# Counting the router's scores in two parts, with the turn of the rows between them

## The chip, the cores and the metric

The kernel runs on one core of one Trainium2 chip. The metric is the device time of one execution in microseconds (us), lower is better. TensorE, VectorE, ScalarE, GpSimd and SyncE each run their own queue in program order and meet at semaphores; in the rows they are PE (PEld: its weight loads), DVE, ACT, POOL and SP (SPq: the queue from which SyncE issues its DMAs). TensorE writes its results to PSUM; the other tiles lie in SBUF.

## The reference, cut to what matters

```python
x = x + attention(layernorm(x))      # 8 batches of 512 rows x 256; 16 heads of 16; sigmoid weights, divided by their sum
x = x + ffn(layernorm(x))
def ffn(x):                          # per batch
    scores = x @ w_router
    top_idx = top_k(scores, 384)     # 0.75 of 512 rows
    out = x; out[top_idx] = gelu(x[top_idx] @ w_block)
```

The rank of a row (how many rows score higher, ties by index) decides whether it takes the gelu branch ("routed") or passes.

## The kernel before

The eight batches run as a pipeline over steps b = -1 to 8. In step b TensorE does the scores and weighted sums of batch b in eight quads; between them it slips the small products of its neighbours: the q, k and v projections of batch b + 1 (jobs `qk`, `v`) and, of batch b - 1, the output projection (`y`), the router's scores as a row (`sc`) and the product with w_block (`h`). Steps 2 to 5 are one hardware loop; 1 and 6 are written out with the same order on each engine, and 6 has two `qk` jobs more, for the last batch. Steps 7 and 8 have code of their own.

All fp32 products go in three passes of a high and a low part (fp32r): ScalarE copies the high part, VectorE or GpSimd subtracts to get the low one. The rows of batch b - 1 reach TensorE's layout in this chain, which the change touches:

1. VectorE writes the normalised rows xn2 (`norm_2`, L1255).
2. SyncE writes them to memory (`rows_to_memory`, L454) and reads them back as blocks in two halves (`rows_from_memory`, L465, four DMAs of 64 KB a half). The issue of the second half stands in SyncE's queue behind a stack load (L419) and a spill (L391).
3. VectorE turns each half in 32 x 32 blocks (`turn_rows`, L1220; it waits for the landing of that half).
4. ScalarE takes the high part (`hi_rows`, L935, at fixed places in quads 5 and 6 of its own order).
5. VectorE takes the low part (`lo_rows`, L1228), and TensorE's job `h` of that half can start.

Beside this, VectorE counts for each of four chunks of 128 rows how many scores are higher (`count_higher`, L1371 to L1375: three instructions a chunk, two for chunk 0), and `choose` (L1384 to L1387) sums the counts and writes the masks `routed` and `passed`. GpSimd waits for `passed` in `residual_base` (L1767, L1771, twice each) and behind it has `inverse_root` of batch b + 2 (L1750) and `output` (L1784). SyncE loads the input rows x1 of batch b (L557) once `residual_base` is done. GpSimd's `lo_attention(b, 0)` (L1760) comes ahead of `residual_base` in its queue.

Behind `choose` VectorE goes on with `take_values(b + 1, 0)` (L1345, L1347), which empties the PSUM bank of the first `v` job, `normalise(b, 2)` (L1319 to L1325: a transpose of ps_o, the sum `den`, its reciprocal, the product `att_x`), `gelu_arg` (L1391), `stats_1`, `gelu(b - 1, 0)`, `norm_1` (L1193), `take_values(b + 1, 1)` and `gelu(b - 1, 1)` (L1399). The last of these frees the PSUM bank of `h` 1, and the first `qk` job of the next step waits for that bank.

Of the kernel before, what the change touches and what calls it, by code (L numbers as in the profile page):

```python
# [30 lines left out]
TC = S // P  # L31
# [67 lines left out]
def is_last(b):  # L99
    return isinstance(b, int) and b == LAST  # L100
# [44 lines left out]
def nth(b, per, i=0):  # L145

    return b * per + i + 1


def layer(nc, x, wq_t, wk_t, wv_t, wo_t, w_router, w_block, out):  # L150
# [6 lines left out]
    with ExitStack() as ctx:  # L157
# [966 lines left out]
        def _(dve):  # L1124
# [90 lines left out]
            def turn_rows(b, i):  # L1215

                dve.wait_ge(rows_in, b * 128 + 64 * (i + 1))
                dve.wait_ge(hi["nt"], nth(b + 2, 2, 1))
                own = slice(i * BLOCKS // 2, (i + 1) * BLOCKS // 2)
                nc.vector.transpose(xn_c[:, own, :, :].rearrange("p s c j -> p (s c j)"),  # L1220
                                    xn_b[:, own, :].rearrange("p s w -> p (s w)")).then_inc(rows_turned, 1)

            def lo_rows(b, i):

                dve.wait_ge(hi["xt"], nth(b, 2, i))
                own = slice(i * Q, (i + 1) * Q)
                blocks = xn_c[:, i * BLOCKS // 2:(i + 1) * BLOCKS // 2, :, :].rearrange("p s c j -> p c s j")
                nc.vector.tensor_tensor(xn2_t[:, 1, :, own].rearrange("p c (s j) -> p c s j", j=BLOCK), blocks,  # L1228
                                        xn2_t[:, 0, :, own].bitcast(F32).rearrange("p c (s j) -> p c s j", j=BLOCK),
                                        ALU.subtract).then_inc(taken["xt"], 1)  # L1230
# [134 lines left out]
            def count_higher(b, chunks):  # L1365

                dve.wait_ge(taken["sc"], nth(b, 1))
                for t in chunks:
                    own = score[:, t:t + 1]
                    if t > 0:  # L1370
                        nc.vector.tensor_scalar(higher[:, t, 0:t * P], s_row[:, 0:t * P], own, None, ALU.is_ge,  # L1371
                                                ALU.add, accum_out=count[:, t, 0:1])
                    nc.vector.tensor_scalar(higher[:, t, t * P:S], s_row[:, t * P:S], own, None, ALU.is_gt, ALU.add,
                                            accum_out=count[:, t, 1:2])
                    op = nc.vector.scalar_tensor_tensor(higher[:, t, S:S + P], s_row[:, t * P:(t + 1) * P], own,  # L1375
                                                        before[:, :], ALU.is_equal, ALU.mult,
                                                        accum_out=count[:, t, 2:3])
                if chunks[-1] == TC - 1:
                    op.then_inc(rank_done, 1)

            def choose(b):

                dve.wait_ge(rank_done, nth(b, 4, 0))
                nc.vector.tensor_reduce(rank[:, :], count[:, :, :], AX_X, ALU.add).then_inc(rank_done, 1)  # L1384
                dve.wait_ge(rank_done, nth(b, 4, 1))
                nc.vector.tensor_scalar(routed[:, :], rank[:, :], float(TOP), None, ALU.is_lt).then_inc(rank_done, 1)
                nc.vector.tensor_scalar(passed[:, :], rank[:, :], float(TOP), None, ALU.is_ge).then_inc(rank_done, 1)  # L1387
# [152 lines left out]
            def last_step():  # L1540
                b = LAST
                normalise(b - 1, 3)
                set_values(b)
                lo_attention(b - 1, 1)
                half_normalise(0)
                stats_2(b - 1, 0)
                half_normalise(1)
                stats_2(b - 1, 1)
                half_normalise(2)
                norm_2(b - 1, 0)  # L1550
                norm_2(b - 1, 1)
                router(b - 1)
                half_normalise(3)
                take_scores(b - 1)
                count_higher(b - 1, (0, 1))
                lo_part("xt", b - 1, 0, xn2_t)
                lo_part("xt", b - 1, 1, xn2_t)
                half_normalise(4)
                count_higher(b - 1, (2, 3))
                choose(b - 1)  # L1560
                last_base(b - 1, 0)
                half_normalise(5)
                half_residual(0)
                half_chunk_stats(0)
                half_stats_2(0)
                last_base(b - 1, 1)
                half_normalise(6)
                half_norm_2(0)
                chunk_router(0)
                chunk_router(1)  # L1570
# [41 lines left out]
            def step(b, on):  # L1612
                if is_last(b):
                    last_step()
                    return
                if isinstance(b, int) and b == B:
                    tail()
                    return
                first = isinstance(b, int) and b == -1
                turning = on[1] and not (isinstance(b, int) and b + 1 < TURNED)  # L1620
                if on[-1]:
                    normalise(b - 1, 3)
                if on[0] and not (isinstance(b, int) and b == 0):
                    if not (isinstance(b, int) and b == 1):
                        split_rest(b, 2)
                    split_rest(b, 3)
                if on[0]:
                    set_values(b)
                if turning:
                    turn_blocks(b + 1)  # L1630
                if on[-1]:
                    stats_2(b - 1, 0)
                if on[0]:
                    normalise(b, 0)
                if turning:
                    lo_blocks(b + 1, 0)
                if on[-1]:
                    norm_2(b - 1, 0)
                if turning:
                    lo_blocks(b + 1, 1)  # L1640
                if on[-1]:
                    stats_2(b - 1, 1)
                if on[1] and not first and not turning:
                    lo_part("nt", b + 1, 0, xn_t)
                    lo_part("nt", b + 1, 1, xn_t)
                if on[-1]:
                    norm_2(b - 1, 1)
                    router(b - 1)
                if on[1]:
                    split_rest(b + 1, 0)  # L1650
                if first:
                    direct_slots(0)
                if on[0]:
                    normalise(b, 1)
                if on[-1]:
                    turn_rows(b - 1, 0)
                if on[1]:
                    split_rest(b + 1, 1)
                if first:

                    direct_slots(1)
                    low_weights(2)
                    direct_slots(2)
                    low_weights(3)
                    low_weights(4)
                    direct_slots(3)
                    split_rest(0, 2)
                    stats_1(1)
                    split_rest(0, 3)
                if on[-1]:  # L1670
                    count_higher(b - 1, range(TC))
                    choose(b - 1)
                    lo_rows(b - 1, 0)
                    turn_rows(b - 1, 1)
                if isinstance(b, int) and b == LAST - 1:
                    split_rest(b + 1, 2)
                if on[1]:
                    take_values(b + 1, 0)
                if on[0] and not on[-1]:
                    normalise(b, 2)  # L1680
                if isinstance(b, int) and b == 0:
                    split_rest(b + 1, 2)
                if on[-1]:
                    lo_rows(b - 1, 1)
                if on[-1]:
                    normalise(b, 2)
                if isinstance(b, int) and b == LAST - 1:
                    split_rest(b + 1, 3)
                if on[-1]:
                    gelu_arg(b - 1, 0)  # L1690
                    gelu_arg(b - 1, 1)
                if first:
                    norm_1(1)
                if on[2] and not first:
                    stats_1(b + 2)
                if on[-1]:
                    gelu(b - 1, 0)
                if on[2] and not first:
                    norm_1(b + 2)
                if on[1]:  # L1700
                    take_values(b + 1, 1)
                if on[-1]:
                    gelu(b - 1, 1)
# [185 lines left out]
```

## Time and profile before

| | |
|---|---|
| three runs | 383.98, 383.57, 383.15 us; median 383.57 |
| the profiled execution | 383.11 us, of which the span in the trace 381.3 us |
| busy: TensorE | 358.1 us (94% of the span) |
| busy: ScalarE | 314.3 us (82%) |
| busy: VectorE | 309.4 us (81%) |
| busy: GpSimd | 96.1 us (25%) |
| granted clock of TensorE | 0.997 |

The span is what the engines' records cover; the 1.8 us around it are start and end of the program. The share of busy time is an average over the whole kernel, and says nothing of where in a step an engine waits. Of a row in a timeline the first number is its start in us from the span's start, the second how long it took; in brackets stands how long its engine was idle before it, and what ended that.

### The profile page before, as it was taken

Reading aid. Unit: us, or ns where it says so; the run is one execution under the profiler, and the core shown is the slowest. Engines: PE = TensorE matmul, PEld = TensorE weight load, DVE = VectorE, ACT = ScalarE, POOL = GpSimd, SP = SyncE. Lnnn points to the kernel's source line nnn. Section 1 sums busy time; section 2 is a strip of 40 time slices with the busy share of each in tenths; the row PEclk is TensorE's granted clock in tenths of the full one; section 3 lists DMA queues with packets and bytes.
Section 4 is the critical chain, followed back from the end, with each engine's and each line's share of the span. In section 5 each row is a group of like instructions: output and inputs, shape, how many; then the busy total and the mean of one; then the engine's idle time right before and its main releaser. Section 6 shows DMA issues by size and latency. Waiting matters only on the chain.

```text
span 381.3 us, 8030 instructions
## 1 busy us (share of the span) xinstructions
PE 358.1 (94%) x2632; PEld 200.1 (52%) x2632; DVE 309.4 (81%) x938; ACT 314.3 (82%) x393; POOL 96.1 (25%) x93
## 2 busy tenths in 40 slices
PE   7999999998999998999989998999989999999982
PEld 7754444545454545444535463545455446567672
DVE  5964355789978999789988899789997896679897
ACT  4578888888879977889878989799779898988871
POOL 4010012005321073202530063210632034120233
PEclk9999999999999999999999999999999999999998
DMA  7479385859975995779948697769957679790011
GB/s 221 150 196 194 128 172 140 221 148 273 162 234 154 235 236 138 248 162 277 192 127 242 174 264 158 234 131 272 211 130 238 154 204 205 208 196 2 2 58 55
DMA packets 61082, 68.11 MB, mean 179 GB/s; under 512 B 29376, under 2 KB 46144, under 8 KB 61056
## 3 DMA queue, kind: packets, MB, share of 16 engines
q1 hardware_dynamic: 61056, 67.78, 69.1%
q8 instruction: 14, 0.23, 0.3%
q14 instruction: 12, 0.10, 0.1%
HBM read 39.98 MB, written 27.26 MB: 176 GB/s over the span
## 4 chain that ended last, share of the span: by engine, by line
issue 35%; PE 28%; DVE 18%; POOL 12%; DMA 3%; ACT 2%; SPq 1%; DVEq 0%; POOLq 0%
PE ps_m L587 8%; PE ps_o L730 7%; PE ps_s L707 4%; PE ps_o L779 4%; POOL base L1767 3%; PE ps_s L757 3%; POOL att_t L1760 3%; POOL base L1771 3%; DVE stats L1127 2%; POOL rstd L1755 2%; DVE xn L1193 2%; POOL rstd L1750 2%; ACT pr L962 1%; DVE h_out L1399 1%; DMA xn_blocks<-xn 1%
## 5 line engine op out<-in xcount | busy, mean ns | idle before, releaser
L962 ACT ACTIVATE pr<-ps_s 128x1024 f32<-128x1024 f32 x256 | 248.6, 1027 | 24.7 <-PE ps_s L707 19.5
L730 PE MATMUL ps_o<-pr,v_x 128*32 128x512 f32 x896 | 107.9, 598 | 0.3 <-DVE v_in L1347 0.2
L707 PE MATMUL ps_s<-qk_st 48*128 48x512 f32 x448 | 85.4, 453 | 1.3 <-ACT pr L962 0.6
L707 PEld LDWEIGHTS ps_s<-qk_st 48*128 48x128 f32 x448 | 36.5, 184 | 65.7 <-ACT pr L962 51.9
L730 PEld LDWEIGHTS ps_o<-pr,v_x 128*32 128x32 f32 x896 | 23.3, 109 | 50.1 <-issue 49.0
L1760 POOL TENSOR_TENSOR att_t<-att,att_t 128x512 fp32r<-128x512 f32 x13 | 16.7, 1288 | 108.7 <-ACT att_t L955 108.7
L1277 DVE TENSOR_TENSOR split<-ps_m,split 128x512 fp32r<-128x512 f32 x32 | 21.8, 680 | 11.9 <-ACT split L948 11.9
L587 PE MATMUL ps_m<-xn_t,wq 128*128 128x512 f32 x90 | 24.9, 412 | 5.6 <-DVE h_out L1399 5.6
L1755 POOL TENSOR_TENSOR rstd<-ve,minus_half 128x2 f32<-128x2 f32 x14 | 9.8, 702 | 79.8 <-DVE ve L1250 79.8
L587 PE MATMUL ps_m<-wv,xn_t 128*128 128x256 f32 x192 | 26.8, 289 | 0.0
L1319 DVE STREAM_TRANSPOSE o_x<-ps_o 128x512 f32<-128x512 f32 x28 | 19.9, 711 | 8.4 <-PE ps_o L730 7.8
L587 PEld LDWEIGHTS ps_m<-wv,xn_t 128*128 128x128 f32 x192 | 23.7, 188 | 5.3 <-issue 5.2
L948 ACT CAST split<-ps_m 128x512 fp32r<-128x512 f32 x32 | 18.9, 592 | 7.6 <-PE ps_m L587 6.8
L587 PE MATMUL ps_m<-xn_t,wk 128*128 128x512 f32 x90 | 24.3, 405 | 0.0
L1784 POOL TENSOR_TENSOR y_out<-base,h_out 128x512 f32<-128x512 f32 x14 | 18.0, 1289 | 25.0 <-DVE h_out L1399 20.2
L587 PE MATMUL ps_m<-wb,xn_t 128*128 128x256 f32 x144 | 19.9, 288 | 4.3 <-DVE xn_t L1228 4.3
L587 PE MATMUL ps_m<-wo,att_t 128*128 128x256 f32 x168 | 23.7, 290 | 0.1
L587 PEld LDWEIGHTS ps_m<-wo,att_t 128*128 128x128 f32 x168 | 20.9, 188 | 4.1 <-issue 3.9
L587 PEld LDWEIGHTS ps_m<-xn_t,wq 128*128 128x128 f32 x90 | 15.7, 188 | 13.7 <-DVE h_out L1399 7.7
L587 PEld LDWEIGHTS ps_m<-wb,xn_t 128*128 128x128 f32 x144 | 17.9, 188 | 7.1 <-issue 7.1
L587 PEld LDWEIGHTS ps_m<-xn_t,wk 128*128 128x128 f32 x90 | 16.1, 188 | 4.7 <-issue 1.0
L1325 DVE TENSOR_TENSOR att_x<-o_x,rden 128x256 f32<-128x256 f32 x28 | 17.1, 611 | 1.0
(153 smaller groups left out, 516.4 us busy)
## 6 DMA issues: line engine op xcount, KB each, us to landing
qk_st<-qk_parts SPq DMA_DIRECT2D x62, 256.0 KB, 4.4
qk_parts<-split SPq DMA_DIRECT2D x28, 512.0 KB, 4.6
qk_st<-qk_parts SPq DMA_DIRECT2D x62, 128.0 KB, 5.2
out<-y_out SPq DMA_DIRECT2D x15, 256.0 KB, 3.1
x_in<-in_L_attn_x SPq DMA_DIRECT2D x7, 512.0 KB, 5.4
x<-in_L_attn_x SPq DMA_DIRECT2D x7, 512.0 KB, 6.4
xn_blocks<-xn SPq DMA_DIRECT2D x6, 512.0 KB, 2.6
xn_b<-xn_blocks SPq DMA_DIRECT2D x24, 128.0 KB, 3.4
```

What stands on the lines that cost most here:

```text
L587: mm = nc.tensor.matmul(ps_out, left(l, c), right(r, c), start=c == 0 and n == 0, stop=c == HC - 1 and n == len(PASSES) - 1)
L707: mm = nc.tensor.matmul(ps_s[:, n % 2, tile * S:(tile + 1) * S], k_st[rows, pair, kc * P:(kc + 1) * P], q_st[rows, pair, :], start=True, s ...
L730: mm = nc.tensor.matmul(ps_o[j * VW:(j + 1) * VW, :], v_x[:, kc, GROUP * g + j, :], pr[:, p, kk, j, :], start=kc == 0, stop=kc == TC - 1)
L779: mm = nc.tensor.matmul(ps_o[j * VW:(j + 1) * VW, 0:Q], v_x[:, kc, GROUP * g + j, :], weights[:, j % 2, j // 2, :], start=kc == 0, stop=kc ...
L948: nc.scalar.copy(split_part(i, 0), ps_m[bank_of("qk", i, b)][:, :]).then_inc(part1, 1)
L962: nc.scalar.activation(pr[:, r % 2, kk, 2 * pair:2 * pair + 2, :].rearrange("p j q -> p (j q)"), ps_s[:, n % 2, :], ACT.Sigmoid, scale=SCA ...
L1277: nc.vector.tensor_tensor(split_part(i, 1), ps_m[bank_of("qk", i, b)][:, :], split_part(i, 0).bitcast(F32), ALU.subtract).then_inc(taken[" ...
L1319: nc.vector.transpose(o_x[:, :, :].rearrange("p c w -> p (c w)"), ps_o[:, :]).then_inc(o_turned, 1)
L1325: nc.vector.tensor_tensor(att_x[:, :, g % 2, :], o_x[:, :, 0:D], rden[:, g, :].unsqueeze(2).broadcast_to([P, BLOCKS, D]), ALU.mult).then_i ...
L1755: nc.gpsimd.tensor_tensor(rstd2[:, own], ve2[:, own], minus_half[:, own], ALU.pow).then_inc(rstd2_done, 1)
L1760: nc.gpsimd.tensor_tensor(att_t[:, 1, i, :], att[:, i, :], att_t[:, 0, i, :].bitcast(F32), ALU.subtract).then_inc(att_lo, 1)
L1784: nc.gpsimd.tensor_tensor(y_out[:, chunks, :], base[:, chunks, :], h_out[:, chunks, :], ALU.add).then_inc(out_ready, 1)
```

## The change

In steps 1 to 6 VectorE's order changes. Before: `count_higher` of all four chunks, `choose`, `lo_rows(0)`, `turn_rows(1)`, [in step 6 `split_rest(7, 2)`], `take_values(b + 1, 0)`, `lo_rows(1)`, `normalise(b, 2)`. After: `count_higher` of chunks 0 and 1, `lo_rows(0)`, `turn_rows(1)`, `count_higher` of chunks 2 and 3, [`split_rest(7, 2)`], `take_values(b + 1, 0)`, `lo_rows(1)`, `choose`, `normalise(b, 2)`. No instruction is added or removed, and the other engines' queues are as they were.

```diff
                 if on[-1]:
-                    count_higher(b - 1, range(TC))
-                    choose(b - 1)
+
+                    count_higher(b - 1, (0, 1))
                     lo_rows(b - 1, 0)
                     turn_rows(b - 1, 1)
+                    count_higher(b - 1, (2, 3))
                 if isinstance(b, int) and b == LAST - 1:
                     split_rest(b + 1, 2)
...
                 if on[-1]:
+
                     lo_rows(b - 1, 1)
-                if on[-1]:
+                    choose(b - 1)
                     normalise(b, 2)
```

## Rows read from the trace of the kernel before

**Rows 1.** Who waited for whom: us in total, times, longest.

```profile
PE ps_m L587 <- DVE h_out L1399: 5.6, 5, 1.1
PE ps_m L587 <- DVE xn_t L1228: 4.3, 5, 1.0
```

**Rows 2.** Timeline of VectorE in step 3, 174 to 194 us.

```profile
174.19 0.74 DVE L1373 TENSOR_SCALAR_CACHE_REDUCE higher<-s_row,score 128x512 bf16<-128x512 f32 x1
...
176.19 0.47 DVE L1371 TENSOR_SCALAR_CACHE_REDUCE higher<-s_row,score 128x256 bf16<-128x256 f32 x1
...
178.66 0.97 DVE L1386 TENSOR_SCALAR routed<-rank 128x4 f32<-128x4 f32 x1
...
179.61 0.68 DVE L1228 TENSOR_TENSOR xn_t<-xn_c,xn_t 128x512 fp32r<-128x512 f32 x1
180.21 0.70 DVE L1220 STREAM_TRANSPOSE xn_c<-xn_b 128x512 f32<-128x512 f32 x1
...
181.60 1.51 DVE L1228 TENSOR_TENSOR xn_t<-xn_c,xn_t 128x512 fp32r<-128x512 f32 x1
...
184.36 1.29 DVE L1325 TENSOR_TENSOR att_x<-o_x,rden 128x256 f32<-128x256 f32 x1
...
193.12 0.86 DVE L1399 SCALAR_TENSOR_TENSOR h_out<-h_sig,routed,ps_m 128x256 f32<-128x256 f32 x2
```

**Rows 3.** Timeline of GpSimd in the same step.

```profile
178.32 1.29 POOL L1760 TENSOR_TENSOR att_t<-att,att_t 128x512 fp32r<-128x512 f32 x1 [11.11 <-ACT att_t L955]
179.78 1.42 POOL L1767 TENSOR_TENSOR base<-xn,passed 128x512 f32<-128x512 f32 x1 [0.17 <-DVE passed L1387]
...
184.09 1.28 POOL L1771 TENSOR_TENSOR base<-base,x 128x512 f32<-128x512 f32 x1
```

**Rows 4.** Timeline of VectorE elsewhere: three instructions, by start.

```profile
89.39 1.38 DVE L1375 SCALAR_TENSOR_TENSOR higher<-s_row,score,before 128x128 bf16<-128x128 f32 x1
...
161.84 0.43 DVE L1325 TENSOR_TENSOR att_x<-o_x,rden 128x256 f32<-128x256 f32 x1
...
194.64 0.83 DVE L1321 TENSOR_SCALAR den<-o_x 128x16 f32<-128x16 f32 x1
```

**Rows 5.** Last issues of the rows' second half (ns each, starts), steps 1, 2, 3, 6.

```profile
L465 SPq DMA_DIRECT2D xn_b<-xn_blocks x1: 452/452/452, 86.9 to 86.9; - x1
...
DMA to landing us min/median/max: 3.8/3.8/3.8
...
L465 SPq DMA_DIRECT2D xn_b<-xn_blocks x1: 452/452/452, 130.4 to 130.4; - x1
...
DMA to landing us min/median/max: 4.2/4.2/4.2
...
L465 SPq DMA_DIRECT2D xn_b<-xn_blocks x2: 451/472/494, 173.3 to 173.9; - x2
DMA to landing us min/median/max: 4.0/4.1/4.2
...
L465 SPq DMA_DIRECT2D xn_b<-xn_blocks x1: 543/543/543, 307.7 to 307.7; - x1
...
DMA to landing us min/median/max: 4.6/4.6/4.6
```

**Rows 6.** Timelines of VectorE and TensorE in step 6.

```profile
306.75 0.73 DVE L1373 TENSOR_SCALAR_CACHE_REDUCE higher<-s_row,score 128x512 bf16<-128x512 f32 x1
...
314.31 0.40 DVE L1347 COPY v_in<-ps_m 128x256 f32<-128x256 f32 x1
...
314.77 1.66 PE L587 MATMUL ps_m<-xn_t,wk 128*128 128x512 f32 x6
```

**Rows 7.** Timelines of SyncE's queue and TensorE, steps 6 and 7.

```profile
317.96 0.40 SPq L557 DMA_DIRECT2D x<-in_L_attn_x x1
...
329.24 3.60 SPq L419 DMA_DIRECT2D qk_st<-qk_parts x8
...
338.34 0.74 PE L757 MATMUL ps_s<-qk_st 48*128 48x256 f32 x8
```

## The prediction

> **What bounds the kernel now.** I read the busy shares first: TensorE is busy 94% of the span, so little is left to win, and it has to come out of the places where TensorE waits. The list of waits names two that come once a step in steps 1 to 5 [rows 1]: 5.6 us in all for the last gelu product of VectorE (L1399), and 4.3 us for the low part of the rows (L1228). The change aims at the second. The timeline of VectorE says which of them sets the length of a step. From the start of the counting (call it T, 174.19 in step 3) to the end of L1399 (193.12 + 0.86 = 193.98) VectorE works nearly without a gap [rows 2], and TensorE's first `qk` job of the next step then starts at once. So in steps 1 to 5 this stretch of VectorE is on the path that sets the end; a wait that TensorE or ScalarE loses inside it comes back as a longer wait for L1399. Only what moves the end of VectorE's stretch counts. In step 6 it is otherwise: L1399 is in no wait there (five times, not six), and TensorE is the bound.
>
> **What a step costs in the stretch now.** The two halves of the counting: 176.19 - 174.19 = 2.00 us for chunks 0 and 1; 178.66 - 176.19 = 2.47 us for chunks 2 and 3, the sum of counts and the gap of about 0.12 us ahead of it, so 2.15 us for the chunks, 0.2 us for the sum. Low part: 180.21 - 179.61 = 0.60 us. Turn: 0.63 us (0.70 less the overlap of about 0.07 that neighbours have). All [rows 2].
>
> Four instructions of VectorE are longer than they need be, each with a GpSimd instruction beside it. `routed` takes 0.97 us for 4 elements and ends at 179.63, as L1760 of GpSimd does at 179.61; `att_x` takes 1.29 us where it takes 0.43 alone, and ends 0.28 us behind L1771 (184.09 + 1.28 = 185.37); the second low part takes 1.51 where the first takes 0.68; `den` takes 0.83 for 16 elements at 194.64 [rows 2, 3, 4]. Transposes, and instructions with a PSUM operand, do not show this. I read it as: such an instruction starts only when GpSimd's current one is over. By the Trainium skill (GPSIMD Engine Reference, "Specifications") the two engines share SBUF interfaces, with contention for VectorE instructions that have two SBUF inputs or run in a two-port mode; the trace agrees, 1.29 against 0.43 us. It speaks against this change, since GpSimd's base work is moved, not shortened.
>
> **The change, part by part.** After chunks 0 and 1 and the first low part VectorE is ready for the second turn at T + 2.00 + 0.07 + 0.60 = T + 2.67. ScalarE's high part of the first half is there by then. But the turn waits for the landing of the second half of the rows. In the kernel before, that landing was hidden behind all the counting. It is now late: the last DMA of the half starts at 86.9, 130.4, 173.9 and 307.7 us in steps 1, 2, 3 and 6, and lands 3.8, 4.2, 4.2 and 4.6 us later [rows 5]: at 90.7, 134.6, 178.1, 312.3. T is 174.19 in step 3 and 306.75 in step 6 [rows 2, 6]; with steps of 44.2 us it is 129.95 in step 2, and in step 1, whose step is a little longer, 85.5. So the landing is l = 5.2, 4.65, 3.9 and 5.6 us behind T; I take 3.9 for steps 4 and 5 also. VectorE idles l - 2.67: 2.5, 2.0, 1.2, 1.2, 1.2 and 2.9 us. Nothing in the change moves that DMA: it stands in SyncE's queue behind a stack load and a spill that come before T. Queued behind the waiting turn are the second half of the counting, the values, the second low part, `choose`, and the whole of the stretch up to L1399.
>
> By the Trainium skill (DMA: Bandwidth & Descriptors, "Anatomy of one DMA") one DMA costs about 2.0 us plus its bytes over 436 kB per us, about 2.15 us for 64 KB. By that estimate the half would land at T + 1.9 and nobody would wait; the rows have nearly twice that, with other queued transfers beside it, and the sum goes by the rows.
>
> From the landing on: pickup 0.05, turn 0.63, chunks 2 and 3 2.15, values 0.65 (they lose a short wait for ScalarE), second low part 0.60 (GpSimd is idle now, so not 1.51), sum 0.2, the two masks 0.15 (not 0.97, L1760 is over). That is T + l + 4.43 for the end of `choose`. GpSimd starts its base work 0.17 us later and takes 1.42 + 0.08 + 1.28 us for the first pair [rows 3]. The transpose of ps_o runs beside it; `den` waits for the end of L1767, `att_x` for that of L1771 and ends 0.28 behind it: T + l + 4.43 + 0.17 + 2.78 + 0.28, or T + l + 7.7. Before it ended at 185.65 = T + 11.46 [rows 2]. So a step changes by l - 3.8. What `routed` and the second low part win (0.8 + 0.9 us) pays for `den` (about 0.7 us lost) and for a good part of the wait for the landing, no more.
>
> Step 1: 5.2 - 3.8 = 1.4, less 0.3 because there one count instruction was blocked (89.39, 1.38 us [rows 4]) and `routed` was not, so both sums differ: 1.1. Step 2: 4.65 - 3.8, 0.8. Steps 3, 4, 5: 0.1 each. Behind `att_x` nothing differs: `gelu_arg`, the statistics and GpSimd's second pair of base instructions end about together, 0.5 us ahead of when L1750 is wanted.
>
> Step 6: TensorE's second extra `qk` job (wk) uses the bank that `take_values(7, 0)` empties. Now it starts at 314.77, right behind 314.31 + 0.40 = 314.71 [rows 6]: it is already at the edge. After: T + 5.6 + 0.05 + 0.63 + 2.15 + 0.57 (split) + 0.65 = T + 9.65 = 316.4, 1.65 us later, in a part where TensorE is the bound. Nothing gives it back before the end.
>
> The sum: 1.1 + 0.8 + 0.3 + 1.65 = 3.85 us. Against the profiled execution's 383.11 that is 386.96; that execution lay 0.46 us under the median, so I forecast 383.57 + 3.85 = 387.4 us. The unknown in each term is the landing; the ends are the least and the greatest l of the rows, 3.9 and 5.6. With 3.9 in all six steps the sum is 0.5 us (step 6 then has no loss); with 5.6 in all it is 5 x 1.8 + 1.65 = 10.6 us, which needs the loop's DMAs to be as late as the last step's, and only a part of that is credible.
>
> **The rivals.**
> - *The landing is not later than T + 2.67.* For it: most of the 48 DMAs of L465 are not slow. Against: the rows of the steps themselves. VectorE then reaches chunk 2 at T + 3.3, and its two-input instruction at T + 4.1 = 178.3, just as GpSimd's L1760 starts (178.32 [rows 3]). If it gets in first, `choose` ends at T + 7.5 and a step wins 0.8 us: 5 x 0.8 = 4, 379.6 us, faster. It decides at l of about 3.0. If it is blocked, as at 89.39 [rows 4], it loses 1.0 us and the step is even. Chance 0.07.
> - *Gains and losses cancel.* l is near 3.9 in every step, since earlier steps' delays give SyncE's queue time: 383.6 to 384.2 us. For it: the steps of the loop come out at 0.1 each. Against: steps 1 and 6 are written out, and theirs are the worst rows. Chance 0.15.
> - *The base work's delay reaches the last stack load.* In step 6 `passed` comes about 5 us later, so x1 is loaded at about 323 instead of 317.96, and both spills of the last batch stand behind that load in SyncE's queue. The stack load, which waits for their landing, issues at 329.24, 11.3 us behind the load of x1, and its first pair is needed at 338.34 [rows 7], 9.1 us on. If the 11.3 us stay, it issues at 334.5, and TensorE, itself 1.65 us later, wants it at 340.0, 5.5 us on. The fourth issue starts 1.35 us behind the first (3.60 / 8 each), and with at least the 4.6 us of [rows 5] to land (these are larger) that is 5.95 or more: a loss of 0.5 to 1.5 us, taken as 1, 388.4 us. For it: the queue's order. Against: x1 and the spills would then run with less beside them, so I think 2 us of the 5 survive, which is harmless. Chance 0.10.
>
> **How the numbers follow.** The forecast's mechanism at its size has 0.68. A run of this kernel tells 0.2%, about 0.8 us, from no change. Faster: the first rival and a tail of the second, 0.09. Same: most of the second, 0.13. Slower: forecast, third rival and the rest, 0.78. The range leaves out the first rival and some of the second below, and a sum above 6 us: 383.2 to 389.6 us.
>
> **What would show it.** Right: VectorE idle before L1220 of the second half by 1 to 3 us a step, ended by DMA xn_b; L1228 of the second half at 0.7 us, `routed` at 0.17; `den` at 1 us and `att_x` still near 1.3; TensorE's wait for L1228 gone and that for L1399 about doubled; in step 6 a wait of the wk job for `v_in` of 1.6 us. Wrong: no idle time ahead of the turn, or TensorE's wait for L1399 not grown, which would mean that VectorE's stretch was not what set the step.

## The result, and the profile of the changed kernel

The changed kernel takes 387.72 us (median of four runs, 387.25 to 389.41), the kernel before 383.7 us in the same comparison: ratio 1.0114, 95% interval 1.0081 to 1.0148. It is slower by 1.1%, and the forecast was 387.4 us. Two runs of experiments further down, 395.41 us of the second and 391.21 us of the fifth (spare products in the changed kernel), lie over 1.5% above the fastest of their kernel: the ratios leave them out, the medians given do not (without them 388.74 and 387.74 us).

The profiled execution took 387.99 us, its span 386.2 us against 381.3. First the waits of the changed kernel (us in total, times, longest), which answer to [rows 1]:

```profile
DVE xn_c L1220 <- DMA xn_b<-xn_blocks: 12.3, 6, 3.1
...
PE ps_m L587 <- DVE h_out L1399: 8.4, 5, 1.7
...
PE ps_m L587 <- DVE xn_t L1228: 4.0, 3, 1.9
```

The first row is new: VectorE waits once in each of the six steps for the landing of the rows' second half. TensorE's wait for L1399 has grown from 5.6 to 8.4 us, that for the low part is almost as long as before, but now in three steps (1.87 us in step 1, 1.75 in step 2, 0.39 in step 5) instead of five. Then VectorE in step 3, against [rows 2] and [rows 4]; T is 178.47 here:

```profile
178.47 0.74 DVE L1373 TENSOR_SCALAR_CACHE_REDUCE higher<-s_row,score 128x512 bf16<-128x512 f32 x1
...
180.48 0.69 DVE L1228 TENSOR_TENSOR xn_t<-xn_c,xn_t 128x512 fp32r<-128x512 f32 x1
182.20 0.71 DVE L1220 STREAM_TRANSPOSE xn_c<-xn_b 128x512 f32<-128x512 f32 x1 [1.03 <-DMA xn_b<-xn_blocks]
...
185.72 0.67 DVE L1228 TENSOR_TENSOR xn_t<-xn_c,xn_t 128x512 fp32r<-128x512 f32 x1
...
186.51 0.17 DVE L1386 TENSOR_SCALAR routed<-rank 128x4 f32<-128x4 f32 x1
...
187.52 0.38 DVE L1321 TENSOR_SCALAR den<-o_x 128x16 f32<-128x16 f32 x1
...
188.22 1.29 DVE L1325 TENSOR_TENSOR att_x<-o_x,rden 128x256 f32<-128x256 f32 x1
```

and GpSimd beside it, against [rows 3] (its lines have moved by two: L1769 is L1767 of before, L1773 is L1771):

```profile
182.60 1.30 POOL L1762 TENSOR_TENSOR att_t<-att,att_t 128x512 fp32r<-128x512 f32 x1 [11.10 <-ACT att_t L955]
186.83 1.04 POOL L1769 TENSOR_TENSOR base<-xn,passed 128x512 f32<-128x512 f32 x1 [2.93 <-DVE passed L1387]
187.95 1.28 POOL L1773 TENSOR_TENSOR base<-base,x 128x512 f32<-128x512 f32 x1
```

The second low part has its 0.67 us (1.51 before), `routed` its 0.17 (0.97), and `att_x` is still held until GpSimd's second instruction is over. Step by step, from the timelines of both profiles (T is the start of L1373; the last three columns are behind T):

| step | T before, after | idle ahead of the turn, after | start of the turn, before, after | end of att_x, before, after | end of L1399, before, after |
|---|---|---|---|---|---|
| 1 | 85.52, 86.00 | 2.88 | 6.25, 5.56 | 11.70, 12.77 | 20.03, 21.10 |
| 2 | 129.95, 132.76 | 3.06 | 6.03, 5.75 | 11.47, 12.97 | 19.80, 21.29 |
| 3 | 174.19, 178.47 | 1.03 | 6.02, 3.73 | 11.46, 11.04 | 19.79, 19.36 |
| 4 | 218.41, 222.26 | 1.21 | 6.03, 3.90 | 11.46, 11.12 | 19.79, 19.44 |
| 5 | 262.62, 266.13 | 1.70 | 6.04, 4.39 | 11.48, 11.61 | 19.80, 19.93 |
| 6 | 306.75, 310.39 | 2.39 | 6.03, 5.09 | 11.46, 12.90 | 18.91, 20.11 |

What moves the end of att_x moves the end of L1399 by the same amount in steps 1 to 5, and the next T with it, with one exception. From step 1 to step 2 T moves by 2.33 us more than before (46.76 against 44.43), but L1399 only by 1.07. The rest is TensorE, behind its wait at the end of step 1:

```profile
107.16 2.23 PE L587 MATMUL ps_m<-xn_t,wq 128*128 128x512 f32 x6 [1.70 <-DVE h_out L1399]
109.18 2.58 PE L587 MATMUL ps_m<-xn_t,wk 128*128 128x512 f32 x6
```

In the kernel before the same 12 matmuls took 1.67 and 1.56 us. The stretches of that time (length, busy us and count of PE, PEld, DVE, ACT, POOL, then the granted clock, DMA share, GB/s):

```profile
106.00:108.00 2.00, 0.84 (x4) 0.71 (x5) 1.97 (x5) 1.21 (x2) 0.75 (x1) 1.00 0.65 262
108.00:110.00 2.00, 2.00 (x6) 1.55 (x5) 1.77 (x4) 0.50 (x1) 0.54 (x1) 0.50 0.08 18
110.00:112.00 2.00, 2.00 (x7) 1.28 (x7) 0.81 (x2) 0.91 (x3) 1.08 (x1) 0.64 0.78 177
```

The granted clock is 0.5 (1.2 of 2.4 GHz), after two waits of TensorE, 1.87 us at 93.9 and 1.70 us at 105.5. The waits alone do not settle it: step 2 of the same profile has waits of 1.75 and 1.68 us, steps 3 to 5 have 1.68 to 1.69, and the clock stays at 1 there. And in step 6 TensorE stands where the prediction put it, against [rows 6]:

```profile
319.63 1.65 PE L587 MATMUL ps_m<-xn_t,wk 128*128 128x512 f32 x6 [1.25 <-DVE v_in L1347]
```

The account of the 4.9 us between the two spans: 0.5 before the first changed step (nothing ahead of it is changed, and in the profiles of all the kernels here this T lies between 85.4 and 86.4), 1.1 in step 1, 1.3 at the lower clock, 1.5 in step 2, -0.4, -0.3 and +0.1 in steps 3 to 5, 1.2 in step 6.

### The profile page after: what moved, and what is told of

Read it like the earlier page. It is cut to its first block, busy times and chain, and to the rows that moved or that the text cites. A ratio compares the mean times of both kernels' runs of the same rounds, so it can differ in the third digit from the quotient of the medians.

```text
span 386.2 us, 8030 instructions
## 1 busy us (share of the span) xinstructions
PE 358.8 (93%) x2632; PEld 200.5 (52%) x2632; DVE 301.0 (78%) x938; ACT 314.5 (81%) x393; POOL 92.2 (24%) x93
## 4 chain that ended last, share of the span: by engine, by line
issue 36%; PE 22%; DVE 17%; POOL 11%; DMA 7%; SPq 4%; ACT 2%; POOLq 0%; DVEq 0%
PE ps_m L587 6%; PE ps_o L730 5%; PE ps_o L779 3%; DMA xn_b<-xn_blocks 3%; PE ps_s L707 3%; PE ps_s L757 3%; DMA xn_blocks<-xn 3%; POOL att_t L1762 3%; POOL base L1773 3%; POOL base L1769 2%; SPq L465 2%; POOL rstd L1752 2%; DVE xn L1193 2%; DVE stats L1127 1%; POOL rstd L1757 1%
## 5 line engine op out<-in xcount | busy, mean ns | idle before, releaser
L587 PE MATMUL ps_m<-xn_t,wk 128*128 128x512 f32 x90 | 25.3, 419 | 1.3 <-DVE v_in L1347 1.3
L587 PEld LDWEIGHTS ps_m<-xn_t,wk 128*128 128x128 f32 x90 | 17.0, 197 | 6.3 <-DVE v_in L1347 1.7
L1769 POOL TENSOR_TENSOR base<-xn,passed 128x512 f32<-128x512 f32 x12 | 13.6, 1132 | 24.1 <-DVE passed L1387 24.1
```

What stands on the lines that cost most here:

```text
L587: mm = nc.tensor.matmul(ps_out, left(l, c), right(r, c), start=c == 0 and n == 0, stop=c == HC - 1 and n == len(PASSES) - 1)
L1769: nc.gpsimd.tensor_tensor(base[:, chunks, :], xn2[:, chunks, :], passed[:, chunks].unsqueeze(2).broadcast_to([P, 2, H]), ALU.mult).then_in ...
```

## The experiments

Each group of four ran on one chip with its own runs of the kernel before (383.4, 383.86 and 383.2 us). Theory A is the landing of the rows' second half, B the late mask, C that TensorE's longer waits cost its clock as well, D that they do not. Spare products write to a bank that is overwritten afterwards; they add work and leave nothing out.

**The turn behind the second half of the counting.**

```diff
-                    turn_rows(b - 1, 1)
                     count_higher(b - 1, (2, 3))
+                    turn_rows(b - 1, 1)
```

> The changed kernel with one thing put back in part: the second turn of the rows stands behind the second half of the counting instead of ahead of it; the mask stays late. Theory A (the loss is VectorE's wait for the landing of the rows' second half): the turn is wanted 2.15 us later, at T + 4.8, so the wait of 1 to 3 us a step falls to at most 1 us, in steps 1 and 6 only. GpSimd's lo_attention at T + 4.1 to T + 5.4 now meets the last count instruction in the loop's steps, which costs about 0.9 us there. About 381 us, faster than the kernel before. Theory B (the loss comes from the late mask: GpSimd's base work now lies under normalise, and the load of x1 under the next step's traffic): the mask is as late as in the changed kernel, so the time stays at 386 to 388 us.

Measured: 381.1 us, ratio 0.9927 (0.9899 to 0.9956). One turn in six still waits for the DMA, 0.56 us. The collision with GpSimd is there too; VectorE in step 3 of this kernel:

```profile
178.97 1.08 DVE L1375 SCALAR_TENSOR_TENSOR higher<-s_row,score,before 128x128 bf16<-128x128 f32 x1
179.99 0.70 DVE L1220 STREAM_TRANSPOSE xn_c<-xn_b 128x512 f32<-128x512 f32 x1
```

The mask stands as late in the order as in the changed kernel, and 6.6 us are gone: A holds, B falls.

**The mask directly behind the counting.**

```diff
                     turn_rows(b - 1, 1)
                     count_higher(b - 1, (2, 3))
+                    choose(b - 1)
...
                     lo_rows(b - 1, 1)
-                    choose(b - 1)
```

> The changed kernel with the mask directly behind the second half of the counting, where GpSimd's base work meets the second low part again. The turn still stands between the halves. Theory A: the wait for the landing is untouched, 12 us in six steps; only the collisions with GpSimd are moved, and att_x ends at T + l + 7.5 against T + l + 7.25: 387.5 to 389 us. Theory B: the loss was the late mask, so the time returns to about 384 us.

Measured: 388.97 us, ratio 1.0131 (1.0106 to 1.0157). VectorE waits 11.5 us for the landing. With the mask back in its early place the loss is all there, so the turn between the two halves is enough for it, and the late mask did not bring the wait for the landing about. Whether the early mask costs anything on top is not shown: the interval overlaps that of the changed kernel. One stretch at clock 0.5 is in this profile too, in step 2, behind a wait of 2.37 us for the low part.

**The late mask alone.**

```diff
                 if on[-1]:
                     count_higher(b - 1, range(TC))
-                    choose(b - 1)
                     lo_rows(b - 1, 0)
                     turn_rows(b - 1, 1)
...
                     lo_rows(b - 1, 1)
+                    choose(b - 1)
```

> The kernel before with the late mask alone: all four chunks are counted in one go, then the first low part, the turn, the values, the second low part, and then the mask. Theory A: the turn is wanted at T + 4.8, about where the rows have landed; the mask no longer waits for lo_attention on GpSimd (0.8 us) and the second low part meets no GpSimd instruction (0.8 us), while den loses some 0.4 us: att_x ends about 1.1 us earlier in each of steps 1 to 5, 378 to 379 us. Theory B: the late mask alone gives the whole loss: 386 us or more.

Measured: 384.05 us (381.37 to 385.26, ten runs), ratio 1.0002 (0.9981 to 1.0024). B falls here too, but A's number missed by 5 us. Two things of it are in the profile. The first low part starts just behind GpSimd's lo_attention in the loop's steps, and is held until that is over; in step 3:

```profile
179.70 1.81 DVE L1228 TENSOR_TENSOR xn_t<-xn_c,xn_t 128x512 fp32r<-128x512 f32 x1
...
179.68 1.29 POOL L1761 TENSOR_TENSOR att_t<-att,att_t 128x512 fp32r<-128x512 f32 x1 [11.10 <-ACT att_t L955]
```

so att_x wins 0.4 us a step in the loop, not 1.1. And its profile has three stretches of 3.4 us at clock 0.5, the first of them behind L1399 in step 1, the same place as in the changed kernel. TensorE's wait there is 1.70 us, 1.13 in the kernel before. The other two stand behind waits of 1.67 and 1.68 us in steps 2 and 5; steps 3 and 4 have the same wait and keep their clock. The first, in step 1:

```profile
104.88 2.30 PE L587 MATMUL ps_m<-xn_t,wq 128*128 128x512 f32 x6 [1.70 <-DVE h_out L1399]
106.98 2.50 PE L587 MATMUL ps_m<-xn_t,wk 128*128 128x512 f32 x6
```

The mean granted clock of its ten runs was 0.981 to 0.995; the fastest run, 381.37 us, had 0.995, the slowest, 385.26, had 0.982.

**The rows' second half read ahead of the spill.**

```diff
                     stack(value, 1, range(1, 2))
-                    spill(value, 0)
                     rows_from_memory(value, 1)
+                    spill(value, 0)
```

> The changed kernel, and in SyncE's queue the reads of the rows' second half stand ahead of the first spill instead of behind it. Theory A: they start 0.4 us earlier and share the DMA engines with 512 KB less, so they land 0.8 to 1.5 us earlier behind T; VectorE's wait for them falls from 12.3 us in all to about 6, and the time to about 382 us. Theory B: the wait is not what sets the step; the time stays within 1 us of 387.7. A third way: the spill that is now later delays the stack load of the next batch, and TensorE waits for that.

Measured: 384.55 us, ratio 1.003 (1.0015 to 1.0045), with everything of the change kept. The turn waits 5.3 us in four steps instead of 12.3 in six, and not at all in steps 3 and 5, where it starts at T + 2.61. So the time follows the landing: A holds in its direction, but its number, 382 us, is missed by 2.5. The mean granted clocks were 0.983 to 0.994, and the profile has two stretches at 0.5, behind the waits for L1399 in steps 2 and 4. These two steps are 45.2 and 45.0 us long, steps 3 and 5, with no such stretch and no wait for the landing, 43.0 and 42.9; from the end of L1399 to the next T it is 25.7 us with the stretch and 24.4 without. So what the landing gives is in part lost again to the clock. The third way is not it: TensorE waits 0.6 us in all for a stack load.

**Spare products ahead of TensorE's wait for L1399**, in the changed kernel and in the one with the late mask alone.

```diff
+        WARM_STEP = 5
...
+                if kind == "qk" and i == 2 and off == 0 and not (isinstance(b, int) and b < 2):
+                    pe.wait_ge(taken["h"], nth(b - 2, 2, 0))
+                    warm_up(WARM_STEP, ps_m[2][:, 0:P])
                 if user is not None:
```

> The changed kernel, and TensorE does five spare 128 x 128 products (10 matmul instructions, about 1.2 us) into a free bank ahead of the first qk job of steps 2 to 6, where it otherwise waits 2 us for L1399. Nothing else is moved. Theory C (beside the landing, the longer wait of TensorE costs its clock: 3.4 us at 0.5 behind the wait in step 1 of the changed kernel, in which 12 matmuls took 1.3 us longer): the granted clock stays at 1 up to the end of the loop in the profile, the twelve matmuls take 3.2 us again, and the time falls by 1.3 us or, where a run had two such stretches, 2.5: about 386.3 us. Theory D (the stretch at the lower clock has nothing to do with the wait): it comes as often as before and the time stays at 387.7 or rises a little.

> The kernel before with the late mask alone (384.05 us, three stretches at clock 0.5 in its profile), and the same spare products. Theory C: no stretches, 3 x 1.2 us less: 380 to 381 us, which makes the late mask by itself a gain of about 3 us that the clock had eaten. Theory D: 384 us.

Measured: 387.81 us for the changed kernel, ratio 1.0134 (1.0082 to 1.0186), its profiled run 385.23 at clock 0.995 with no stretch at 0.5 in the loop, two others 387.7 to 387.9 at 0.988 and 0.992, and the fourth 391.21 at 0.988. That decides nothing, and the 2.8 us between its profiled run and that of the changed kernel are not the clock alone, as VectorE's wait for the landing is 1.8 us shorter too. For the late mask alone the effect is clear of noise: 381.64 us, ratio 0.9943 (0.9922 to 0.9964), all six runs at 0.996 to 0.998. That is 2.4 us less, where theory C had 3 to 4. In step 1 of the changed kernel with them:

```profile
104.50 1.38 PE L582 MATMUL ps_m<-ident 128*128 128x128 f32 x10
106.25 1.67 PE L588 MATMUL ps_m<-xn_t,wq 128*128 128x512 f32 x6 [0.37 <-DVE h_out L1403]
107.75 1.56 PE L588 MATMUL ps_m<-xn_t,wk 128*128 128x512 f32 x6
```

**The control: the kernel before with the same products.**

> The kernel before with the same spare products ahead of the first qk job of steps 2 to 6 and nothing else: the control for the filled kernels. Its waits there are 1.1 us (PE) and its profile had no stretch at the lower clock, so theory C gives no change, 383.5 us, or a few tenths more where the products outlast the wait. If it comes out 1 us or more faster, the gain of the filled kernels is no proof for the waits that the changes lengthened.

Measured: 384.11 us, ratio 1.0022 (1.001 to 1.0033). They cost 0.2% where nothing is to be saved. So the 0.6% between 1.0002 and 0.9943 is not a gain that the products bring by themselves: C holds for the late mask. What it takes besides a wait stays open. In the profiles of the kernels without spare products (the kernel before, the changed one and five of the experiments), TensorE waits 1.67 to 1.70 us for L1399 in 18 places, and a stretch at 0.5 follows seven of them; it follows none of the 16 waits for L1399 of 0.95 to 1.40 us.

**Spare products at both waits of the changed kernel.**

```diff
                 elif kind == "h":
+                    if i == 1:
+                        warm_up(WARM_STEP, ps[:, 0:P])
                     pe.wait_ge(taken["xt"], nth(m, 2, i))
```

> The changed kernel with the spare products at both of TensorE's long waits: ahead of the first qk job, and into its own bank ahead of the second h job, which in the changed kernel waits up to 1.9 us for the low part of the rows. With the first wait alone filled, one run took 385.23 us (clock 0.995) and the others 387.7 at 0.988 to 0.992. Theory C: all runs near 385.3 us, clock 0.994 or more; what stays above 383.5 is the landing wait of steps 1, 2 and 6. Theory D: 387.8 us and clocks of 0.99 again.

Measured: 387.02 us (384.9 to 388.87), ratio 1.011 (1.0072 to 1.0148). The clocks are 0.995 to 0.997 in all five runs, as C says, but the time is not 385.3. In part the products cost it themselves: in step 6 TensorE is the bound, and L1399 ends at T + 21.26 instead of T + 20.11 there. So the lower clock is shown as a part of the loss in the changed kernel's profiled execution; how much of its median it makes is not shown, as the ratio here, 1.011, is no smaller than its 1.0114 beyond the noise. The spread of 4 us at nearly one clock is from elsewhere. VectorE's wait for the landing is 11.3 us in the profile here, 10.5 in the one before, 12.3 in the changed kernel: it may differ as much between runs, but only profiled runs show it.

**The old order in step 6 alone.**

```diff
+                    late = not (isinstance(b, int) and b == LAST - 1)
-                    count_higher(b - 1, (0, 1))
+                    count_higher(b - 1, (0, 1) if late else range(TC))
+                    if not late:
+                        choose(b - 1)
                     lo_rows(b - 1, 0)
                     turn_rows(b - 1, 1)
-                    count_higher(b - 1, (2, 3))
+                    if late:
+                        count_higher(b - 1, (2, 3))
...
-                    choose(b - 1)
+                    if late:
+                        choose(b - 1)
```

> The changed kernel with the old order in step 6 alone. The bank of the first v job is emptied as early as before, so TensorE's wait there (1.25 us for v_in in the profile of the changed kernel) is gone, and nothing behind it gives the time back: 387.7 - 1.25 = 386.5 us. Against that: if the loss of step 6 were hidden later on, 387.7 us.

Measured: 385.75 us, ratio 1.0069 (1.0036 to 1.0102). Against 1.0114 that is 1.7 us less, but the two intervals overlap, so the times alone would allow 1.25 us and also nearly nothing. The traces decide it: from T of step 6 to the end of the span there are 74.6 us here, 74.6 in the kernel before and 75.8 in the changed one. In its profile the wk job of step 6 starts 8.03 us behind the T of 309.19, as it did 8.02 behind T in the kernel before, with no wait for v_in:

```profile
317.22 1.65 PE L587 MATMUL ps_m<-xn_t,wk 128*128 128x512 f32 x6
```

**Towards a better order**: the turn behind the counting, with the spare products; then the rows' reads ahead of the spill as well; then, instead of that, the last two-input count instruction behind the turn.

> The turn behind the second half of the counting and the mask late (381.1 us, no stretch at the lower clock in its profile but granted clocks of 0.994 to 0.996 in three of its timed runs), and the same spare products. Theory C: 0 to 1 us less, 380.3 us, and a closer spread of the runs. Theory D: 381.1 us or more.

> The turn behind the counting, mask late, spare products (379.8 us), and SyncE reads the rows' second half ahead of the first spill. The turn's waits of 0.3 us in step 1 and 0.65 us in step 6 go away: 379.0 to 379.5 us. Against that: the later spill holds up the stack load (with this order in the changed kernel the steps were by turns 43.0 and 45.2 us long), 380 to 382 us.

> The turn behind the counting, mask late, spare products (379.8 us), and the last count instruction of chunk 3, the one with two SBUF inputs, stands behind the turn instead of ahead of it. At T + 4.55 the turn then runs beside GpSimd's lo_attention (T + 4.1 to T + 5.4) instead of the count instruction waiting for it; the count instruction waits 0.25 us at T + 5.2. att_x ends at T + 10.3 instead of T + 10.69 in steps 2 to 5: 4 to 5 times 0.35 us less, 378.2 us. If the collision with GpSimd is not what holds that instruction: 379.8 us.

Measured: 379.8 us, ratio 0.9884 (0.9855 to 0.9914); 380.11 us, 0.992 (0.9901 to 0.9939); 379.18 us, 0.9902 (0.9886 to 0.9919). Reading the rows earlier brings nothing once the turn doesn't wait for them. In the last of them, step 3:

```profile
176.50 0.70 DVE L1224 STREAM_TRANSPOSE xn_c<-xn_b 128x512 f32<-128x512 f32 x1
177.13 0.46 DVE L1371 SCALAR_TENSOR_TENSOR higher<-s_row,score,before 128x128 bf16<-128x128 f32 x1
```

The count instruction takes 0.46 us instead of 1.08, and att_x ends at T + 10.26 instead of 10.69 in steps 3 to 5, as expected. But the time is the same as the first's within their intervals, and the 378.2 us expected are missed by 1: with the turn wanted earlier, VectorE waits for the landing again, 0.81 us in step 2 and 1.19 in step 6. Its four runs lie within 0.6 us. All three are faster than the kernel before by about 1%, and than the changed one by about 2%.

## Why the prediction was right, and where its terms were not

*VectorE's stretch from T to L1399 sets the steps 1 to 5.* Right. The columns for att_x and L1399 move together, TensorE's wait for L1399 grew, and the kernels that shorten the stretch are faster.

*The turn would wait for the landing.* Right, and shown: it waits in all six steps, 12.3 us against the 11 of the prediction's list (2.5 + 2.0 + 3 x 1.2 + 2.9), and when the turn is taken out of the way of the landing the loss becomes a gain. The sizes differ: step 2 waited 3.06 instead of 2.0, step 6 2.39 instead of 2.9. By the Trainium skill (DMA: Bandwidth & Descriptors, "Anatomy of one DMA"), which fits its 2.0 us plus bytes over 436 kB per us to DMAs that GpSimd issues, 64 KB would by estimate land 2.15 us behind the issue. The traces do not agree, for DMAs that SyncE issues: the last read of the half took 4.2 us in step 2 of the kernel before and 5.4 in that of the changed one. Nor does it follow from the estimate that nobody would wait, as the prediction has it from step 3: with the issues of [rows 5] the landing would be at T + 3.5 in step 1 and T + 3.1 in step 6, behind the T + 2.67 at which VectorE is ready.

*att_x ends at T + l + 7.7.* The mis-sized term. In steps 1 to 5 it ends 7.3 to 7.4 us behind the landing (7.2 to 7.3 behind the start of the turn). The base instruction's 1.42 us of [rows 3] had VectorE's first low part beside it (179.61 to 180.29 in [rows 2]); beside a transpose it takes 1.04. The interference works both ways, and I had taken a hindered duration for a free one. With it, and with landings up to 0.2 us earlier than the 3.9 taken, steps 3 and 4 come out 0.3 to 0.4 us shorter than before, not 0.1 longer. Step 1 has the forecast 1.1 us because two errors cancel: the landing came 0.3 us later behind T, the rest 0.4 us sooner.

*The signs.* Three of those named did not come. `den` took 0.38 to 0.50 us, not 1, as the shorter base instruction was over sooner. TensorE's wait for the low part is not gone, 4.0 us against 4.3: in steps 1 and 2 the late landing puts the end of the second low part at T + 9.7 and T + 9.9, where it was T + 9.2 and T + 8.9. And the wait for L1399 grew by half, not to the double.

*Step 6 loses 1.65 us.* The mechanism is right, at 1.25 us of waiting; the landing was about 0.5 us earlier behind T than I took it.

*Nothing else costs.* The step that was missing: the lower clock behind TensorE's longer wait, 1.3 us in step 1 of the profiled execution. I had the waits growing and did not ask what TensorE's clock does then. In that execution the predicted terms come to 3.1 us instead of 3.85, and the lower clock and the 0.5 us ahead of the changed steps bring it to 4.9. That the sum of 3.85 us is so near to the 4.0 between the medians is luck: its parts are not as near.

*The rivals.* The base work's delay did not reach the last stack load: from T of step 6 to the end of the span the profiles have 74.6 us before and 75.8 after, which is the 1.2 of the wk job alone. The load of x1 came 4.0 us later behind T (325.60), as that rival says, but the stack load issued at 332.44, 22.1 us behind T, against 22.5 before. The early landing did not come; gain and loss do not cancel, though steps 3 and 4 gain 0.8 us between them.

What stays open: why the landing of step 2 came a full microsecond later behind T than before (its last read was issued no later behind T, at 133.1 against 130.4, but took 5.4 us instead of 4.2), why the same wait of TensorE is followed by the lower clock in some steps and not in others, and how much of the changed kernel's median, over its runs, is clock and how much landing.

## What to carry to other kernels

A wait that no trace shows can still be there, hidden behind the work that a reordering takes away: before moving an instruction up, compare its new time with the landing of every transfer that it waits for, in each written-out step. Moving what gates another engine moves that engine's collisions too, so each must be placed again on both timelines. And if the bound engine of a stretch is not TensorE, what TensorE gains in it comes back as a longer wait, which in some of the profiles here cost clock on top.

## What the runs showed of the hardware

- Three stretches of 3.4 us at clock 0.5 in the kernel with the late mask alone, whose TensorE waited 1.67 to 1.70 us where it had waited 1.09 to 1.13 in the kernel before; two other waits of that length kept their clock, and there was no such stretch in the loop when ten spare matmuls (1.38 us) stood in the wait. The twelve matmuls behind the wait in step 1 took 4.6 us from start to end instead of 3.1.
- A VectorE instruction with two SBUF inputs whose record starts 0.02 us behind the start of a GpSimd one of 1.29 us takes 1.81 us instead of 0.69, and the GpSimd instruction isn't longer for it; one on GpSimd that starts while such a VectorE instruction runs takes 1.42 instead of 1.04.
- The same 64 KB reads, ahead of a 512 KB spill in the queue instead of behind it, let the turn start up to 1.8 us sooner behind T (2.61 against 4.39 in step 5, one profile each).
